# Graph attention layer on one core: items' ends kept in the records' room, three late stores issued by GpSimd

**Profile.** How to read it: one execution, slowest core, us unless ns; L and a number is a source line. 1 busy time by engine, 2 the same in 40 slices (tenths; PEclk the granted TensorE clock), 3 DMA queues, 4 the chain that set the end, 5 groups by cost and what they waited for, 6 DMA issues and landing times. The chain is left out here.

```text
span 2021.4 us, 53813 instructions
## 1 busy us (share of the span) xinstructions
PE 1896.2 (94%) x17562; PEld 1578.1 (78%) x17562; DVE 1298.4 (64%) x3153; ACT 958.7 (47%) x2209; POOL 472.1 (23%) x587
## 2 busy tenths in 40 slices
PE   5999994589999999999999689999999999999997
PEld 4777773367777777777778578888888888888886
DVE  6998856367777777777777745555555555555453
ACT  3222223368787877777777633233333222233221
POOL 0244340344444544444444300000000000000000
PEclk9999997699999999999999789999999999999999
DMA  9999936798887798877776201001000000000000
GB/s 369 393 399 389 360 134 236 256 317 274 281 269 238 250 292 259 265 238 242 222 229 206 67 22 32 32 32 31 31 31 31 26 29 29 31 28 24 31 11 21
DMA packets 177746, 336.57 MB, mean 167 GB/s; under 512 B 52755, under 2 KB 115235, under 8 KB 168992
## 3 DMA queue, kind: packets, MB, share of 16 engines
q0 software_dynamic: 50464, 146.28, 22.9%
q1 hardware_dynamic: 103952, 148.45, 21.1%
q10 hardware_dynamic: 23280, 41.21, 5.8%
HBM read 327.67 MB, written 60.10 MB: 192 GB/s over the span
## 5 line engine op out<-in xcount | busy, mean ns | idle before, releaser
L789 POOL DMA_INDIRECT kv<-kv_tab,att_rec x334 | 338.5, 1013 | 334.4 <-PE att_o_ps L884 145.2
L1204 PE MATMUL ff_hid_ps<-ff_hT,ff_high 128*128 128x256 f32 x2048 | 370.7, 282 | 1.7 <-DVE ff_hT L1354 1.7
L1280 ACT ACTIVATE it_tile<-ff_hid_ps,ff_b 128x256 f32<-128x256 f32 x256 | 107.5, 471 | 476.2 <-PE ff_hid_ps L1204 476.2
L1204 PEld LDWEIGHTS ff_hid_ps<-ff_hT,ff_high 128*128 128x128 f32 x2048 | 320.6, 189 | 9.5 <-DVE ff_hT L1354 2.1
L1220 PE MATMUL ff_w_ps<-ff_high,ff_hid 128*128 128x512 f32 x1024 | 323.1, 396 | 0.0
L912 ACT ACTIVATE att_kT<-att_tr_ps 128x512 f32<-128x512 f32 x330 | 200.5, 607 | 190.8 <-PE att_tr_ps L837 190.8
L1204 PE MATMUL ff_hid_ps<-ff_hT,rest_w1T 128*128 128x256 f32 x1024 | 288.2, 281 | 0.0
L1402 DVE TENSOR_TENSOR ff_hid<-it_tile,ff_hid 128x512 fp32r<-128x512 f32 x128 | 88.5, 692 | 286.2 <-ACT ff_hid L1283 280.9
L837 PE MATMUL att_tr_ps<-att_ident,kv 128*128 128x128 f32 x1320 | 217.6, 288 | 52.0 <-DMA kv<-kv_tab,att_rec 48.2
L925 ACT ACTIVATE att_s<-att_s_ps,att_negm 128x256 f32<-128x256 f32 x652 | 259.5, 509 | 0.0
L989 DVE TENSOR_REDUCE att_gmax<-att_s_ps 128x4 f32<-128x1024 f32 x164 | 200.6, 1223 | 70.6 <-ACT att_s L925 44.5
(11 more groups left out here) (204 smaller groups left out, 2586.3 us busy)
## 6 DMA issues: line engine op xcount, KB each, us to landing
qkv_adj<-in_adj_tab SPq DMA_DIRECT2D x64, 1024.0 KB, 9.6
att_qT<-q_tab SPq DMA_DIRECT2D x165, 128.0 KB
ctx_items<-att_orun SPq DMA_DIRECT2D x162, 130.0 KB
kv_tab<-qkv_kv ACTq DMA_DIRECT2D x7, 2056.0 KB, 23.7
qkv_x<-in_xT ACTq DMA_DIRECT2D x8, 1024.0 KB, 12.9
q_tab<-qkv_q ACTq DMA_DIRECT2D x8, 1024.0 KB, 26.3
it_reset<-in_x SPq DMA_DIRECT2D x16, 512.0 KB, 3.4
ff_cx<-ctx_items SPq DMA_DIRECT2D x62, 130.0 KB, 2.7
```

Of the source, the lines that this page charges most:

```text
L789: return pool.indirect_dma_start(out=out, out_offset=None, in_=src, in_offset=bass.IndirectOffsetOnAxis(ap=index.bitcast(U32), axis=0), ** ...
L1204: mm = pe.matmul(hid_ps[:, n % 2, j * RF:(j + 1) * RF], part(1, k)[:, i, f * P:(f + 1) * P], hT[l][:, i, :], start=(i, l, k) == todo[0], s ...
L1280: ins = act.activation(raw[n % 2][:, cols], hid_ps[:, n % 2, cols], ACT.Relu, bias=b1[:, f:f + 1])
```

**Old kernel.**

| what | before |
|---|---|
| median of 3 runs | 2024.57 us (2023.87 to 2027.74) |
| profiled execution: its time, its span | 2023.06 us, 2021.4 us |
| busy share PE, DVE, ACT, POOL | 94%, 64%, 47%, 23% |
| granted clock 300 to 304, 304 to 308, 308 to 312, 316 to 320 us | 1.00, 0.63, 0.50, 1.00 |
| DMA share 300 to 304, 320 to 334, 340 to 346, 352 to 358 us | 1.05, 0.00, 1.02, 1.02 |
| first instruction of attention (VectorE, memset) | 360.21 us |

**Computes.**

```python
mask = adj.astype(jnp.float32) + jnp.eye(n)
q, k, v = (h @ W.T + b for each of q, k, v).reshape(n, 8, 64)
scores = jnp.einsum('nhd,mhd->hnm', q, k) / sqrt(64)
scores = jnp.where(mask[None] == 0, -1e9, scores)
ctx = jnp.einsum('hnm,mhd->nhd', softmax(scores), v).reshape(n, 512)
h1 = layer_norm(h + ctx @ Wo.T + bo)
h2 = layer_norm(h1 + relu(h1 @ W1.T + b1) @ W2.T + b2)
```

**Change tried.**

`past` moves from the room of the decoding's scratch tiles (`z`) to that of the records, and the wait for the item sums moves from ahead of the first scratch write to ahead of the first record write. The stores of the bits and of group 6's q and kv are issued by GpSimd, after its scatters and after the cells have landed, with a semaphore of their own, `late_out`.

```diff
-        past = room[0:T - 1, 8 * WIDE:8 * WIDE + 1 + IMAX]
-        diag = room[0:T, 9 * WIDE + IMAX:9 * WIDE + IMAX + T]
-        rnd = room[:, 9 * WIDE + IMAX + T:9 * WIDE + IMAX + T + IMAX // NB]
+        past = room[0:T - 1, 16 * WIDE:16 * WIDE + 1 + IMAX]
+        diag = room[0:T, 8 * WIDE:8 * WIDE + T]
+        rnd = room[:, 9 * WIDE:9 * WIDE + IMAX // NB]
         rec = room[:, 16 * WIDE:16 * WIDE + REC * W // CK].bitcast(I32).rearrange("p (w r) -> p w r", r=REC)
...
+        stored = lambda b: 16 * sum(g % 2 == b and g != NG - 2 for g in range(NG))
...
@@ gpsimd, after its scatters
             pool.wait_ge(scattered, 16 * T)
+
+            pool.wait_ge(cells_in, 32)
+            pool.wait_ge(bits_done, T)
+            pool.dma_start(kv_tab[:, KVW:KVX].bitcast(I32).rearrange("(p b) f -> p b f", b=B),
+                           bits[:, :, :, :].rearrange("p b t n -> p b (t n)")).then_inc(late_out, 16)
+            pool.wait_ge(q_done, (NG - 1) * CD)
+            pool.dma_start(*q_rows(NG - 2)).then_inc(late_out, 16)
+            pool.wait_ge(kv_done, (NG - 1) * 2 * TG)
+            pool.dma_start(*kv_rows(NG - 2)).then_inc(late_out, 16)
+            pool.wait_ge(late_out, 16 * 3)
...
@@ scalar, group(g)
-                if g == NG - 1:
-
-                    act.wait_ge(cells_in, 32)
-                    act.dma_start(kv_tab[:, KVW:KVX].bitcast(I32).rearrange("(p b) f -> p b f", b=B),
-                                  bits[:, :, :, :].rearrange("p b t n -> p b (t n)")).then_inc(bits_out, 16)
-                    act.dma_start(*q_rows(g - 1)).then_inc(q_out[(g - 1) % 2], 16)
-                    act.dma_start(*kv_rows(g - 1)).then_inc(kv_out[(g - 1) % 2], 16)
...
@@ scalar, after its last group (likewise in sync, without late_out)
-                act.wait_ge(q_out[b], 16 * NG // 2)
-                act.wait_ge(kv_out[b], 16 * NG // 2)
-            act.wait_ge(bits_out, 16)
+                act.wait_ge(q_out[b], stored(b))
+                act.wait_ge(kv_out[b], stored(b))
+            act.wait_ge(late_out, 16 * 3)
...
@@ vector, decode(k)
-                dve.wait_ge(tile_sum, 2 * len(TILES))
                 do(dve.tensor_tensor(z0, iota_item[:, CELL + 1:WIDE + 1], begun[:, CELL:], ALU.subtract))
...
+
+                dve.wait_ge(tile_sum, 2 * len(TILES))
                 do(dve.tensor_scalar(part(REC_K), pairs_of(z1), -1.0, None, op0=ALU.add))
```

More of the change, by code:

```diff
@@ L175, in project_and_list @@
         pairs_done, fours_done, bits_done = (sem(f"{name}_done") for name in ("pairs", "fours", "bits"))
-        bits_out = sem("bits_out")
+        late_out = sem("late_out")
         cnt_done = sem("cnt_done")
@@ L236, in _ @@
             for b in range(2):
-                sp.wait_ge(q_out[b], 16 * NG // 2)
-                sp.wait_ge(kv_out[b], 16 * NG // 2)
-            sp.wait_ge(bits_out, 16)
+                sp.wait_ge(q_out[b], stored(b))
+                sp.wait_ge(kv_out[b], stored(b))
         @block.gpsimd
```

**After the run.** New time over old: 0.9937, so faster.

The changed kernel took 2013.21 us (median of 12 runs) against 2025.71 us for the kernel before on the same chip: ratio 0.9937, 95% interval 0.9928 to 0.9947, faster by about 12.8 us (0.0063 x 2025.7). Timed a second time it gave 0.9952, interval 0.9939 to 0.9966 (see the last experiment). The one profile of each shows 9.5 us: spans of 2021.4 and 2011.9 us.

A forecast was written before the change was run, and what follows sets the result against it. The prediction took the bulk loads behind ScalarE's last evictions to set the first stage's end, near 351 us instead of 360.2, with later stages unchanged: 2024.6 - 9.5 = 2015 us, range 2010 to 2023 us.

The forecast's parts named there:

- The hold of TensorE by ScalarE's store issues: First stage's last group: 5.72 us wait plus estimated 3 us slower-clock matmuls; ScalarE's last evictions about 9 us earlier.
- The records: End of first stage: VectorE's record store issued near 342 us instead of 355.97, a gain of 13.9 us.
- The new end: First stage's end: bulk loads, 6.5 MB landing in 17 to 20 us each, set it near 351 us.
- the two chains: First stage's end at 360.2 us: records gain 13.9 us, bulk loads only the 9 us of earlier evictions.
- The size: Whole kernel: 2024.6 - 9.5 = 2015 us, with attention and the feed-forward stage unchanged.
- The way to no gain: Slow GpSimd stores land near 348 us, zero fill ends at 360.5; about 2025 us; chance 0.12 within 0.2%.

The follow-up runs named there:

- the last experiment: The changed kernel timed again with no edit, against the kernel before: ratio 0.9952, interval 0.9939 to 0.9966.

**Why the prediction was right.**

It forecast 2015 us, a gain of 9.5 us; the kernel took 2013.2 us, and 0.9937 and 0.9952 times the kernel before in two timings. The traces' gain is 9.4 us in the stretch that the change touches, from the last group's first k/v matmul to attention's first instruction; the first timing's 3 us beyond that are unexplained. The main cause of the measured outcome: with the three stores off ScalarE, its last evictions come 9.1 us earlier after that matmul, and with them the first of the bulk loads is issued 9.1 us and the last of them 8.6 us earlier; the loads end the stage in the changed kernel. With the stores moved alone the stretch was 8.7 us shorter and the kernel 0.9951 times the one before (0.9935 to 0.9968); with the items' ends moved alone it was 0.2 us shorter and the ratio 1.0005 (0.9986 to 1.0025).

- The hold of TensorE by ScalarE's store issues was put at 5.72 us of waiting plus an estimated 3 us of matmuls at the lower clock, 9 us in all. Right. The granted clock fell from 1.00 to 0.50 (0.63 in the mean of the first 4 us), the lower of TensorE's two levels (1.2 against 2.4 GHz), while TensorE waited for the eviction, and was back at 1.00 from 316 us; after the change it stays at 1.00. From the delayed item matmuls to the next chunk's closing matmul (308.34 to 316.46 us before, 303.54 to 308.39 after) the work took 8.12 us before and 4.85 us after, so the lower clock cost 3.3 us. From the last group's first matmul to its last eviction it is 37.86 us before and 28.79 us after.
- The records (the list of items that attention reads) were to be stored near 342 us. The store was issued at 343.64, of which 1.4 us is that the cells (the scattered entries that VectorE decodes) landed later in this run. VectorE's 13.87 us wait for the item sums is gone, but almost none of it shows in the time, as forecast: with the items' ends moved alone VectorE idled 17.70 us, until just after the last bulk load had landed.
- The new end was to be set by the loads, near 351 us. Attention began at 351.78, 0.54 us after the last load had landed (351.24) and 1.94 us after the records (349.84); in the changed kernel's second trace these were 0.58 us (351.57) and 2.68 us (349.47). It is a near thing. In all seven traces attention begins 0.54 to 0.64 us after the later of these two landings. With 4 MB of the loads moved into attention, attention began 4.6 us sooner after the last group's first matmul, 0.59 us after the records. That run alone wouldn't tell the two chains apart, since the records landed in 2.4 us instead of 6.2 there.
- The size is right partly by luck. The forecast took records and loads to end the stage before together, at 360.2 us, and the loads to come 9 us earlier. In the trace the records ended it before, 1.0 us after the last load; that load, counted from the same matmul, landed 8.4 us earlier; the two make the 9.4 us. Of the loads only the large one and the vectors took 17 to 20 us to land, as it said of them all; the load of woT took 10.2 us.
- That early evictions pay only through the loads was shown by issuing the stores from ScalarE after the evictions: these ended as early, but attention began 6 us later than before, 0.54 us after the last load had landed (366.14), and the kernel took 1.0029 times as long (1.0005 to 1.0053).
- The way to no gain, GpSimd slowed beside VectorE and the stores landing near 348 us, didn't come: GpSimd issued them in 1.72, 1.01 and 0.82 us, the last landed 18.0 us later, near 320 us, and VectorE's decoding steps beside them took 0.59 us, as before.

The Trainium skill ("DMA: Bandwidth & Descriptors", section "Issuing engines are not separate DMA queues") says that issuing transfers from several engines saves only the sequencer's time of starting them, which is usually small beside the transfer. The first half agrees: from GpSimd the three stores landed 12.0, 12.8 and 18.0 us after their issues, against 12.8, 14.4 and 12.2 us from ScalarE, and the last of them 23.4 us after the last group's first matmul, against 22.2 us. The second half doesn't hold here: starting the three stores took ScalarE 10.1 us (0.62, 7.44 and 2.02), close to the 12 to 14 us that each took to land, and it was behind these issues that TensorE waited 5.72 us.

**What to carry to other kernels.**

Before moving an engine's DMA issues, read how long each issue holds the engine and what computing work stands behind it in that engine's order; then ask which transfers that work releases, because here the gain ended where the DMA engines were full again. Where two chains end a stage within a few microseconds of each other, size both from the landing of the last transfer of each: here storing the records 12.8 us earlier by itself shortened the stage by 0.2 us, because the loads had landed only 1.0 us ahead of them, and landed 0.9 us later with the records' store among them.

**What was unexpected of the hardware.**

- A DMA issue of ScalarE took 7.44 us with two other stores just ahead of it on its queue (these took 0.38 and 0.62 us), and one took 8.68 us in the run in which the bulk loads followed the stores. GpSimd issued the same three stores in 3.55 us altogether.
- Moving a 4 MB load out of the full end of the first stage into attention's first items gave 4.6 us there and cost 11 to 14 us in attention, where TensorE waited up to 4.34 us for a query tile soon after the load was issued.
